# Two layer norms with two tiles in work at once, and expert results scattered into two arrays

## The edit

In the layer norms the loop is written out; statistics in PSUM, `xc`, `sq`, `lnv` and `rstd` exist twice, and each engine does the first step of tile i + 1 before the second step of tile i. In the experts stage GpSimd issues six gathers, then alternates: scatter e, gather e + 6. Even experts scatter into `out`, odd ones into a new DRAM array `extra`, and a scatter waits for the one two before it. Routing sets `extra` to zero with one DMA. After the last scatter four DMAs add `extra` to `out`.

```diff
 def layer_norm(nc, name, res, xn, ones):
 
 
+
     with Scope(nc, name) as s:
-        mean_ps, var_ps = s.ps("mean_ps"), s.ps("var_ps")
-        xc, sq = s.sb("xc", [P, KD, TW]), s.sb("sq", [P, KD, TW])
-        lnv, rstd, eps = s.sb("lnv", [P, TW]), s.sb("rstd", [P, TW]), s.sb("eps", [P, 1])
-        mean_ready, centred, squared = s.sem("mean_ready"), s.sem("centred"), s.sem("squared")
-        var_ready, rstd_ready, normed, act_step = s.sem("var_ready"), s.sem("rstd_ready"), s.sem("normed"), s.sem("act_step")
-        eps_set = s.sem("eps_set")
+        mean_ps, var_ps = [s.ps(f"mean_ps{j}") for j in range(2)], [s.ps(f"var_ps{j}") for j in range(2)]
+        xc, sq = s.sb("xc", [P, 2, KD, TW]), s.sb("sq", [P, 2, KD, TW])
+        lnv, rstd, eps = s.sb("lnv", [P, 2, TW]), s.sb("rstd", [P, 2, TW]), s.sb("eps", [P, 1])
+        mean_set, centred, squared, var_set = s.sem("mean_set"), s.sem("centred"), s.sem("squared"), s.sem("var_set")
+        ln_set, rstd_set, normed, eps_set = s.sem("ln_set"), s.sem("rstd_set"), s.sem("normed"), s.sem("eps_set")
+        tok = lambda i: slice(i * TW, (i + 1) * TW)
         with nc.Block() as block:
 
             @block.sync
@@ -126,45 +128,79 @@
 
             @block.tensor
             def _(pe):
-                with pe.Fori(0, NT) as i:
-                    pe.wait_ge(centred, i * KD + 1)
+                def mean(i):
+                    if i > 1:
+                        pe.wait_ge(centred, (i - 1) * KD + 1)
                     for k in range(KD):
-                        mm = pe.matmul(mean_ps[:], ones[:], res[:, k, ds(i * TW, TW)], start=(k == 0), stop=(k == KD - 1))
-                    mm.then_inc(mean_ready, 1)
+                        mm = pe.matmul(mean_ps[i % 2][:], ones[:], res[:, k, tok(i)], start=(k == 0), stop=(k == KD - 1))
+                    mm.then_inc(mean_set, 1)
+                def variance(i):
                     pe.wait_ge(squared, (i + 1) * KD + 1)
+                    if i > 1:
+                        pe.wait_ge(ln_set, i - 1 + 1)
                     for k in range(KD):
-                        mm = pe.matmul(var_ps[:], ones[:], sq[:, k, :], start=(k == 0), stop=(k == KD - 1))
-                    mm.then_inc(var_ready, 1)
+                        mm = pe.matmul(var_ps[i % 2][:], ones[:], sq[:, i % 2, k, :], start=(k == 0), stop=(k == KD - 1))
+                    mm.then_inc(var_set, 1)
+                pe.wait_ge(eps_set, 2)
+                mean(0)
+                for i in range(NT):
+                    if i + 1 < NT:
+                        mean(i + 1)
+                    variance(i)
 
             @block.scalar
             def _(act):
+                def square(i):
+                    for k in range(KD):
+                        act.wait_ge(centred, i * KD + k + 2)
+                        if i > 1:
+                            act.wait_ge(var_set, i - 1 + 1)
+                        act.activation(sq[:, i % 2, k, :], xc[:, i % 2, k, :], ACT.Square).then_inc(squared, 1)
+                def root(i):
+                    act.wait_ge(var_set, i + 2)
+                    if i > 1:
+                        act.wait_ge(normed, (i - 1) * KD + 1)
+                    act.activation(lnv[:, i % 2, :], var_ps[i % 2][:], ACT.Ln, bias=eps[:, 0:1], scale=1.0 / DM).then_inc(ln_set, 1)
+                    act.wait_ge(ln_set, i + 2)
+                    act.activation(rstd[:, i % 2, :], lnv[:, i % 2, :], ACT.Exp, scale=-0.5).then_inc(rstd_set, 1)
                 act.wait_ge(eps_set, 2)
                 act.preload_act_table_set("natural_log_exp_and_others")
-                with act.Fori(0, NT) as i:
-                    for k in range(KD):
-                        act.wait_ge(centred, i * KD + k + 2)
-                        act.activation(sq[:, k, :], xc[:, k, :], ACT.Square).then_inc(squared, 1)
-                    act.wait_ge(var_ready, i + 2)
-                    act.wait_ge(rstd_ready, i + 1)
-                    act.activation(lnv[:], var_ps[:], ACT.Ln, bias=eps[:, 0:1], scale=1.0 / DM).then_inc(act_step, 1)
-                    act.wait_ge(act_step, i + 2)
-                    act.wait_ge(normed, i * KD + 1)
-                    act.activation(rstd[:], lnv[:], ACT.Exp, scale=-0.5).then_inc(rstd_ready, 1)
+                square(0)
+                for i in range(NT):
+                    if i + 1 < NT:
+                        square(i + 1)
+                    root(i)
 
             @block.vector
             def _(dve):
+                def centre(i):
+                    dve.wait_ge(mean_set, i + 2)
+                    if i > 1:
+                        dve.wait_ge(normed, (i - 1) * KD + 1)
+                        dve.wait_ge(squared, (i - 1) * KD + 1)
+                    for k in range(KD):
+                        dve.scalar_tensor_tensor(out=xc[:, i % 2, k, :], in0=mean_ps[i % 2][:], scalar=-1.0 / DM, in1=res[:, k, tok(i)],
+                                                 op0=ALU.mult, op1=ALU.add).then_inc(centred, 1)
+                def scale(i):
+                    dve.wait_ge(rstd_set, i + 2)
+                    dve.wait_ge(centred, (i + 1) * KD + 1)
+                    for k in range(KD):
+                        dve.tensor_tensor(xn[:, k, tok(i)], xc[:, i % 2, k, :], rstd[:, i % 2, :], ALU.mult).then_inc(normed, 1)
                 dve.memset(eps[:], 1e-5).then_inc(eps_set, 1)
-                with dve.Fori(0, NT) as i:
-                    dve.wait_ge(mean_ready, i + 2)
-                    dve.wait_ge(normed, i * KD + 1)
-                    dve.wait_ge(squared, i * KD + 1)
-                    for k in range(KD):
-                        dve.scalar_tensor_tensor(out=xc[:, k, :], in0=mean_ps[:], scalar=-1.0 / DM, in1=res[:, k, ds(i * TW, TW)],
-                                                 op0=ALU.mult, op1=ALU.add).then_inc(centred, 1)
-                    dve.wait_ge(centred, (i + 1) * KD + 1)
-                    dve.wait_ge(rstd_ready, i + 2)
-                    for k in range(KD):
-                        dve.tensor_tensor(xn[:, k, ds(i * TW, TW)], xc[:, k, :], rstd[:], ALU.mult).then_inc(normed, 1)
+                centre(0)
+                for i in range(NT):
+                    if i + 1 < NT:
+                        centre(i + 1)
+                    scale(i)
...
-def route(nc, res, xn, ident, a, out, table, slots):
+def route(nc, res, xn, ident, a, out, extra, table, slots):
...
                 sp.dma_start(out[T:T + P, :], zero[:, 0:DM]).then_inc(m["trash_out"], 16)
+                sp.dma_start(extra.rearrange("(j p) d -> p j d", p=P), zero[:, 0:DM].unsqueeze(1).broadcast_to([P, TT + 1, DM])).then_inc(m["trash_out"], 16)
                 for j in range(TT):
...
-def experts(nc, ident, a, out, table, slots):
+def experts(nc, ident, a, out, extra, table, slots):
-    EQ = 4
+    EQ, AHEAD = 4, 6
...
             @block.gpsimd
             def _(pool):
                 pool.wait_ge(w_in[-1], 1)
-                for e in range(E_N):
+
+                def fetch(e):
                     pool.indirect_dma_start(out=xe[:, e, :], out_offset=None, in_=table,
                                             in_offset=bass.IndirectOffsetOnAxis(ap=slots[:, e:e + 1], axis=0)).then_inc(got[e], 16)
+
+                def give(e):
+                    pool.wait_ge(y_set, e + 2)
+                    if e > 1:
+                        pool.wait_ge(summed[e % 2], e // 2 * 16)
+                    pool.indirect_dma_start(out=(out, extra)[e % 2], out_offset=bass.IndirectOffsetOnAxis(ap=slots[:, e:e + 1], axis=0), in_=y[:, e, :], in_offset=None,
+                                            compute_op=ALU.add).then_inc(summed[e % 2], 16)
+
+                for e in range(AHEAD):
+                    fetch(e)
                 for e in range(E_N):
-                    pool.wait_ge(y_set, e + 2)
-                    if e:
-                        pool.wait_ge(summed, e * 16)
-                    pool.indirect_dma_start(out=out, out_offset=bass.IndirectOffsetOnAxis(ap=slots[:, e:e + 1], axis=0), in_=y[:, e, :], in_offset=None,
-                                            compute_op=ALU.add).then_inc(summed, 16)
-                pool.wait_ge(summed, E_N * 16)
+                    give(e)
+                    if e + AHEAD < E_N:
+                        fetch(e + AHEAD)
+                for j in range(2):
+                    pool.wait_ge(summed[j], E_N // 2 * 16)
+                for j in range(4):
+                    n = slice(j * (T // 4), (j + 1) * (T // 4))
+                    pool.dma_start(out[n, :], extra[n, :], accum_op=ALU.add, max_dma_last_dim=4096).then_inc(merged, 16)
+                pool.wait_ge(merged, 4 * 16)
...
+    extra = nc.dram_tensor("extra", (T + P, DM), F32).ap()
```

More of the change, by code:

```diff
@@ L2652, in _ @@
                 sp.wait_ge(m["wt_out"], 17)
-                sp.wait_ge(m["trash_out"], 33)
+                sp.wait_ge(m["trash_out"], 49)
                 for p in range(2):
@@ L2951, in experts @@
```

(8 more changed lines are left out.)

## What the kernel has to compute

```python
def reference(...):
    x = L0_attn_input_                                   # (4, 1024, 256) f32
    xn = _layernorm(x, axis=-1)
    x = x + _L0_attn_ref(xn, ...) + _L0_ffn_ref(xn, ...)
    xn = _layernorm(x, axis=-1)
    x = x + _L1_attn_ref(xn, ...) + _L1_ffn_ref(xn, ...)
    return x

def _L1_ffn_ref(hidden_states, gate_w, bias_corr, up_w, down_w, shared_up_w, shared_down_w):
    # E = 32 experts, each token goes to K = 4, CAP = 128 slots per expert, D = 256, H = 128
    ...
    xe = jnp.zeros((E, CAP, D), flat.dtype).at[e_flat, pos].set(flat[tok], mode='drop')
    h = relu2(jnp.einsum('ecd,ehd->ech', xe, up_w))
    ye = jnp.einsum('ech,edh->ecd', h, down_w)
    gathered = ye[e_flat, jnp.minimum(pos, CAP - 1)]
    gathered = jnp.where(valid[:, None], gathered, 0.0) * topk_w.reshape(-1)[:, None]
    routed = gathered.reshape(T, K, D).sum(axis=1).reshape(B, S, D)
    shared = relu2(hidden_states @ shared_up_w.T) @ shared_down_w.T
    return routed + shared
```

## Where the time went without the edit

| | us |
|---|---|
| median of 3 runs (lowest to highest) | 6293.85 (6283.6 to 6298.6) |
| the profiled execution, its own time | 6287.9 |
| span of that execution in the profile | 6286.1 |
| PE (TensorE) busy | 5211.8 (83%) |
| DVE (VectorE) busy | 4180.1 (66%) |
| ACT (ScalarE) busy | 3481.7 (55%) |
| POOL (GpSimd) busy | 3262.0 (52%) |

### One profiled run, no edit

One profiled execution on the slowest core, in us unless ns is written; L12 is line 12 of the kernel. 1 busy time (PEld: TensorE's weight loads), 2 busy tenths in 40 slices (PEclk: granted clock), 3 DMA queues, 4 the chain that ended last, 5 costly groups with the idle time before them and its releaser, 6 DMA issues. The chain is left out here.

```text
span 6286.1 us, 225455 instructions
## 1 busy us (share of the span) xinstructions
PE 5211.8 (83%) x92797; PEld 3210.6 (51%) x92797; DVE 4180.1 (66%) x5437; ACT 3481.7 (55%) x5538; POOL 3262.0 (52%) x2576
## 2 busy tenths in 40 slices
PE   3798688888569888989898988998898989888780
PEld 1243344444236555556565655655555656555560
DVE  4311767676358878778777778877777877777440
ACT  1132556556357666666666666766666766665220
POOL 0000575675256656656566655655565666656143
PEclk7899888889889999999999999999999999999795
DMA  1000000000010000000000000000000000000132
GB/s 47 0 0 3 13 10 14 13 12 11 30 32 15 13 15 13 15 19 15 12 15 12 14 18 12 15 12 14 12 14 19 15 12 14 12 14 7 66 106 32
DMA packets 129709, 115.79 MB, mean 18 GB/s; under 512 B 15200, under 2 KB 122112, under 8 KB 127744
## 3 DMA queue, kind: packets, MB, share of 16 engines
q1 hardware_dynamic: 122624, 92.64, 4.7%
q0 software_dynamic: 6144, 8.92, 0.8%
HBM read 83.92 MB, written 17.60 MB: 16 GB/s over the span
## 5 line engine op out<-in xcount | busy, mean ns | idle before, releaser
L1475 POOL TENSOR_TENSOR kda_kb<-kda_kb,kda_pr 128x512 f32<-128x512 f32 x384 | 465.3, 1212 | 693.4 <-PE kda_bank L1703 476.4
L2422 DVE TENSOR_TENSOR kda_kq<-kda_kq,kda_pr 128x1024 f32<-128x1024 f32 x384 | 661.6, 1723 | 1.5 <-PE kda_bank L1703 0.7
L1487 POOL TENSOR_TENSOR kda_kraw<-kda_kraw,kda_tq 128x1024 f32<-128x1024 f32 x192 | 571.0, 2974 | 57.7 <-ACT kda_tq L2023 57.4
L1481 POOL TENSOR_TENSOR kda_v<-kda_v,kda_tq 128x1024 f32<-128x1024 f32 x192 | 513.8, 2676 | 112.5 <-ACT kda_tq L2008 112.5
L527 POOL TENSOR_TENSOR ssm_wg<-ssm_wg,ssm_gm 128x512 f32<-128x512 f32 x256 | 351.7, 1394 | 305.3 <-ACT ssm_wg L922 305.1
L1802 PE MATMUL kda_bank<-kda_neg_i,kda_v 128*128 128x128 f32 x1024 | 233.1, 311 | 219.3 <-DVE kda_st L2452 147.3
L2174 ACT ACTIVATE kda_rr<-kda_bank 128x128 f32<-128x128 f32 x512 | 140.9, 275 | 419.3 <-PE kda_bank L1804 417.7
L1802 PEld LDWEIGHTS kda_bank<-kda_neg_i,kda_v 128*128 128x128 f32 x1024 | 177.0, 196 | 381.3 <-issue 282.6
L444 POOL MEMSET ssm_spread_f<- 32x256 f32 x1 | 0.3, 301 | 606.9 <-POOLq L102 606.9
L1582 PE MATMUL kda_bank<-kda_xnb,kda_w_v 128*128 (+1 forms) x512 | 297.4, 704 | 18.6 <-issue 16.3
L2440 DVE COPY kda_uu<-kda_bank 128x128 f32<-128x128 f32 x512 | 144.8, 283 | 246.9 <-PE kda_bank L1813 245.0
(11 more groups left out here) (409 smaller groups left out, 15079.8 us busy)
## 6 DMA issues: line engine op xcount, KB each, us to landing
kda_w_qk<-in_k_wq SPq DMA_DIRECT2D x64, 128.0 KB, 2.3
kda_w_qk<-in_k_wk SPq DMA_DIRECT2D x64, 128.0 KB, 2.2
kda_w_v<-in_k_wv SPq DMA_DIRECT2D x64, 128.0 KB, 2.1
kda_w_o<-in_k_wo SPq DMA_DIRECT2D x64, 128.0 KB, 2.0
ssm_w_in<-in_m_win SPq DMA_DIRECT2D x32, 192.0 KB, 2.7
kda_xnb<-normed SPq DMA_DIRECT2D x5, 1024.0 KB, 5.2
net_res<-in_x SPq DMA_DIRECT2D x1, 4096.0 KB, 12.6
normed<-first_xn SPq DMA_DIRECT2D x1, 4096.0 KB, 11.6
```

What stands on the lines that cost most here:

```text
L1475: pool.tensor_tensor(side, side, prods(l, k)[:, :, 1:2].broadcast_to([P, n, hh]), ALU.mult).then_inc(m["kbs"], 1)
L1481: pool.tensor_tensor(v[:, l.p, :], v[:, l.p, :], tq[:, (i - 1) % 2, :], ALU.add).then_inc(m["v_add"], 1)
L1487: pool.tensor_tensor(kraw[:, 1, :], kraw[:, 1, :], tq[:, (i - 1) % 2, :], ALU.add).then_inc(m["q_add"], 1)
L2422: dve.tensor_tensor(side, side, prods(l, k)[:, :, 0:1].unsqueeze(1).broadcast_to([P, 2, n, hh]), ALU.mult).then_inc(m["sc"], 1)
```

## Timing with the edit

New time over old: 0.987, so faster.

The changed kernel takes 6211.14 us (median of 4 runs, 6208.88 to 6214.84) against 6295.02 us of the kernel before on the same chip (median of 4 runs too): a ratio of 0.987 (0.9853 to 0.9887), 83.9 us less. The profiled executions, 6287.9 and 6214.84 us, are 73 us apart.

A forecast was written before the change was run, and what follows sets the result against it. Both changed places were taken to lie on the path that sets the end, where engines work in turns; layer norms 30 + experts 27 - zeroing 2 = 55 us off 6293.85, giving 6239 us, range 6215 to 6266.

The forecast's parts named there:

- Layer norms: Layer norms, sixteen tiles in two calls: seven intervals per call at 2.14 us saved each give 30 us.
- the covered wait: Layer norms: 2.14 of 7.16 us a tile, VectorE and ScalarE waiting for the variance matmul, covered with two tiles in work.
- The scatters: Experts: scatters start at 6106, when the first result is there; the last lands at 6208 against 6276.
- step of 3.1 us for a gather and a scatter: Experts, GpSimd: an alternating gather and scatter cost 0.95 + 0.30 + 1.56 + 0.30 = 3.1 us; 26 take 81 us.
- The merge: End of experts: 4.2 MB added DRAM to DRAM, 37 us by the scatters' DMA share, ending about 6249.
- Zeroing the second array: 4.3 MB sent ahead of the result stores, most of it hidden; charged 2 us.
- the two terms that were too small: The gains forecast for the layer norms, 30 us, and for the experts after the merge, 27 us.

## Review

### Why the prediction was wrong in size, though right in direction

The forecast was 55 us off, to 6239 us with a range of 6215 to 6266; the kernel came to 6211.14 us, 83.9 off. The main cause of the gain is that two waits on the path are gone: the experts' scatters no longer each wait for the landing of the one before (the stage went from 192.4 to 147.1 us, with the merge of the two arrays in it, and with this part alone the kernel was 43.0 us faster, ratio 0.9929, 0.9912 to 0.9945), and in the layer norms the next tile's work fills the wait for the variance matmul (68.1 and 69.7 us became 44.0 and 41.7, and with this part alone the kernel was 38.5 us faster, ratio 0.9935, 0.9918 to 0.9951).

- **Layer norms, forecast 30 us, 52 in their stages: the step that failed is taking one tile as typical.** The forecast counted 2.14 us for each of 14 intervals from tile to tile, read from a tile in which TensorE was at its upper clock level. The mean interval before was 7.93 us in the first layer norm and 8.19 in the second, not the 7.16 of that tile: in the second, where TensorE waited 2.3 to 3.5 us a tile for the squares, the granted clock was 0.82, and the four passes of a variance took up to 3.68 us at the lower level (1.2 GHz) against 1.98 at the upper (2.4 GHz). With three matmuls added into that idle time 13 of 14 intervals took 7.16 us. With two tiles in work the clock stays up without them (0.95 in the second layer norm). So of a mean interval of about 8.06 us, 0.90 went with the clock and 0.30 with the loops (6.86 us a tile at the upper level with the loops merely written out), each measured in a kernel of its own; the 2.25 left down to 4.61 are the covered wait, close to the 2.14 of the forecast. 3.45 times 14 is 48, and the rest of the 52 lies mostly in the first interval of each stage, 2.77 and 1.72 us. The mechanism in the forecast was right, and its size of the covered wait too.
- **The scatters, forecast to land 114 us after the first gather: right.** They landed after 113.4. The forecast's step of 3.1 us for a gather and a scatter measured 3.19, with GpSimd idle for only 0.30 us ahead of each transfer for most of the stretch. The account was right but the credit was not divided: with all gathers ahead as before and two arrays the stage took 147.8 us, so the earlier start is worth 0.7 us beside them. GpSimd issues the same 64 transfers in either order. With the alternation alone and one array, without a merge, the stage took 174.0 us.
- **The merge, forecast 41 us, measured 23.8: the step that failed is its price.** It was taken from the DMA share of the scatters (0.26 of 143 us, 37 us for the same bytes, and 4 more). That is the share of scatters of 128 KB that each waited for a landing. Four transfers of 1 MB moved 181 GB/s at a share of 0.92 of 23.2 us, which is 21 us. Pieces of 1 KB, as the scatters' rows have, in place of 4 KB made the merge 1.6 us longer, and its share times length 27 us: so the size of a piece is the smaller part of the difference to 37. What of the scatters makes the rest, no run separates. The Trainium skill, in "DMA: Bandwidth & Descriptors" under "Anatomy of one DMA — SWDGE (gpsimd) path", puts a fixed cost of about 2 us on each DMA beside its bytes. The traces agree in kind, with 3.7 us from issue to landing for each scatter of 128 KB and 23.8 us for the four transfers of 1 MB together. By the load of the input at the start, 4 MB in 12.6 us, and the scatters' 37 us, the forecast could have set bounds on both sides.
- **Zeroing the second array, charged 2 us: hidden.** Routing took 216.2 us against 215.4; in all profiles it took 215.0 to 216.3 us with the zeroing and 214.9 to 218.8 without, so no cost shows.
- **Stages that were not changed: not in the forecast, and not explained.** In the profiled pair the state-space mixer was 11.5 us longer and the delta rule 12.1. Differences of this size occur between runs of the same code: in four profiles whose code is the same up to routing (the changed layer norms) the mixer took 1034.5 to 1048.6 us and the delta rule 4180.2 to 4194.9, and in three with the layer norms as before the delta rule took 4168.1 to 4187.9. But the groups differ too: in five profiles with written-out layer norms the mixer took 1034.5 to 1048.6 us (mean 1040.8), in six with loops 1020.8 to 1033.8 (mean 1029.8). With the loops written out and nothing else, the layer norms' stages gave 10.8 us and the kernel gave nothing (ratio 1.0007, 0.9997 to 1.0017). Moving the code by instructions that do nothing did not make the kernel slower (ratio 1.0, 0.9986 to 1.0013), with a mixer of 1033.7 us, so the place of the code, as far as that run moved it, is not shown to be the reason. What shows in the windows is TensorE's clock: the granted clock in the mixer was 0.86 to 0.87 in the six profiles with loops and 0.84 to 0.85 in the five without, and TensorE was busy for 811.6 to 821.3 us in the six, 822.2 to 833.8 in the five, for the same 13248 matmuls. Why the clock differs stays open. With the layer norms alone changed, their stages were 54 us shorter and the kernel 38.5 (31 to 52 by its interval), so some 16 us were lost behind them, and the interval does not fix how much.

The range failed with the sum: the two terms that were too small, by 22 and 18 us, outweighed the 13 or so that the unchanged stages took back (96.6 us in the changed stages of the profiled pair, 83.9 between the medians). Without that loss, which the forecast did not have, it would have been further off.

### What to carry to other kernels

Take the length of a step from its mean over the stage, with the granted clock beside it, and not from its cleanest instance: where TensorE's clock falls while it waits for other engines, as it did here in some tiles and not in others, work in place of the wait gives the clock back too (with three unread matmuls in it, 7.16 us a tile against a mean of 7.93 and 8.19). Price a large transfer by the nearest large transfer; the DMA share of many small ones, each waiting for a landing, does not carry over. Where transfers that accumulate must wait for each other, a second target with one merge can pay: here, with all gathers ahead of them, it halved the step of 32 scatters, from 4.47 to 2.25 us, for a merge of 24 us.

### What the runs showed of the hardware

- Three matmuls per tile whose result nobody reads, added where TensorE waits in the layer norms, made the kernel before faster: 6265.46 us against 6303.46, ratio 0.9938 (0.992 to 0.9956). 11.5 us of the 38 came in the layer norms, by the clock; the rest in other stages, with a delta rule of 4146.5 and 4160.7 us in two profiles against 4168.1 to 4194.9 in the other nine. No run says why.
- An accumulating transfer from DRAM to DRAM of 4.2 MB took 23.8 us in pieces of 4 KB and 25.4 in pieces of 1 KB.
- A scatter that accumulates took GpSimd 1.56 us and landed 3.7 us after its start; in two chains, with no gathers between, such scatters followed each other every 2.25 us, and in one chain every 4.47.
- The state-space mixer, whose code is the same in all eleven profiles, took 1020.8 to 1048.6 us. It was longest where TensorE was busy longest in it, 833.8 us at a granted clock of 0.84, and shortest where it was busy 811.6 us at 0.86. No run says what sets the clock there.
